# Joining two parts of an attention block before the value weights: products by feature and query in place of two sets of output rows

## The chip, the core and the metric

The kernel runs on one core of a Trainium2 chip. The metric is the device time of one execution in microseconds. A core has TensorE (matrix products, into PSUM), VectorE and ScalarE (elementwise work on SBUF and PSUM), GpSimd (elementwise work on SBUF) and SyncE, which issues the transfers. The engines run their own instruction streams in order and meet at semaphores.

## The reference, cut to what matters

Two attention layers over 4096 rows of 256 features, each followed by a layer norm. The change lies in the second one, where `neuron_states` is the first layer's result (called x1 below):

```python
def _L1_gnn_ref(neuron_states, adjacency, Wq, Wk, Wv):
    q = neuron_states @ Wq.T
    k = neuron_states @ Wk.T
    v = neuron_states @ Wv.T
    mask = adjacency.T
    scores = jnp.where(mask, q @ k.T, NEG)
    attn = jax.nn.softmax(scores, axis=1)
    attn = jnp.where(mask, attn, 0.0)
    return attn @ v

x = _layernorm(x + _L0_gnn_ref(adj, x, ...), axis=-1)
x = _layernorm(x + _L1_gnn_ref(x, adj, ...), axis=-1)
```

## The kernel before

**Tiles and steps.** Both layers are cut into 8 blocks of 512 queries (QB), and the 4096 keys into 16 pairs of chunks of 128 (PAIRS). One step handles one pair of one block, so each layer has 128 steps (STEPS) and the kernel 256 (TOTAL), with a lead-in of 20 steps for scores that run ahead (LEAD). Every engine walks through the same steps in a function `step(t)` of its own, and the order of calls in it is written out by hand. No planner moves anything.

**A pair's way.** TensorE computes the pair's scores into two of three rotating PSUM banks (`scores`, line 811), 20 steps ahead. VectorE adds the mask on the way into an SBUF slot (`mask_scores`, line 1366) and keeps a running maximum by key position (`running_max`, line 1382). When a block's maximum is known it is transposed, reduced and spread over the bank `ps_m` (`max_transposes`, line 942; `set_max`; `max_broadcast`, line 948), and VectorE subtracts `ps_m` from the scores (`shift_scores`, line 1418) two steps before the pair's products. ScalarE takes the exponential (line 1195) and rounds it to a high part (`probs_high`, through the helper in line 1117). GpSimd subtracts the high part to get the low one (line 736). All products are done in such high and low parts, three products for one.

**The second layer's turned products.** There the probabilities are multiplied by the rows of x1 first, giving features by queries in two PSUM banks (`turned`, line 983: 12 products 512 wide a step). At the end of a block these are split into high (`turned_high`, ScalarE) and low (`turned_low`, VectorE, through the helper in line 1311), written to a buffer of the queries' splits (`turned_split`), and multiplied by the value weights `w_ev` (`out_product`, also line 811: 6 products 258 wide for a tile of 128 queries, two tiles a step). `out_rows_of` then divides by the row's total and adds the residual (line 1504), and the layer norm follows.

**The first block of the second layer is in two parts.** Some of its rows of x1 come late, since the first layer's last blocks are still being closed. The early part (EARLY, part 8) is steps 128 to 139, the late part (part 9) steps 140 to 143 (LATE is 140), each with a maximum of its own and PSUM banks of its own; the late part's maximum includes the early one. The early part's turned products are split at steps 139 and 140 and multiplied by `w_ev` in steps 142 and 143, and `early_rows_of` keeps them in `accs`, weighted by the exponential of the difference of the maxima (`early_factor`, one value a query row). The late part's go the same way in steps 144 to 146; `out_rows_of` adds the two in `accs` (line 1494) and goes on from there. Parts 10 to 16 are whole blocks: their low halves come one step after the end and their out products in the two steps behind that.

**Order around the change.** Step t on TensorE is: turned products, maximum broadcast, out products, queries, maximum transposes, scores of the pair 20 steps ahead. A bank of the three is filled again only when `bank_done` says that VectorE has read it, in the order that `Banks` numbers. SyncE loads two steps ahead and stores rows from `accs` behind `normed`.

Of the kernel before, what the change touches and what calls it, by code (L numbers as in the profile page):

```python
# [5 lines left out]
F32 = mybir.dt.float32  # L6
# [171 lines left out]
def outs_at(step):  # L178

    for k in range(2):  # L180
        s = ended_at(step, 2 + k)
        if s is not None and EARLY < s < PARTS - 1:
            return s, 2 * k
        if step == LATE + 2 + k:
            return EARLY, 2 * k
    return None
# [68 lines left out]
def adj_resnorm(nc, a, out):  # L255
    banks = Banks()

    with ExitStack() as ctx:
# [29 lines left out]
        max_rows = place("max_rows", [P, QT, P], F32, [run_one_at])  # L288
        accs_at = top[0]
        accs = place("accs", [P, QT, W], F32)  # L290
        w_v = place("w_v", [P, 2, H, D], F32R, [accs_at])
        ebuf = place("ebuf", [P, QT * D], F32)
# [12 lines left out]
        late_max = place("late_max", [P, QT], F32)  # L305
        max_diff = place("max_diff", [P, QT], F32)
        early_factor = place("early_factor", [P, QT], F32)
        dot_diff = place("dot_diff", [P, 2, QT], F32)
# [95 lines left out]
        out_taken = sem("out_taken")  # L404
        out_summed = sem("out_summed")
        x_added = sem("x_added")
# [90 lines left out]
        def turned_split(s):  # L497

            return q_split[:, 1 if s == EARLY else s % 2]

# [306 lines left out]
        def _(pe):  # L807
# [130 lines left out]
            def max_transposes(s):  # L938
                pe.wait_ge(run_set, s + 1)
                wait_past(pe, shifted, FIRST[s])  # L940
                for j in range(QT):
                    last = nc.tensor.transpose(ps_m[:, j * P:(j + 1) * P], run_one[:, j * P:(j + 1) * P], ident[:])  # L942
                last.then_inc(t1_mm, 1)
# [43 lines left out]
            def turned_waits(g):  # L987
                s = part_of(g)
                if g < LATE:
                    pe.wait_ge(rows_hi, g - STEPS + 1)  # L990
                    pe.wait_ge(in_lo[g % RING], 16 * ((g - STEPS) // RING + 1))
                    if g < STEPS + RING:
                        pe.wait_ge(ring_columns, 2 * (g - STEPS) + 2)
                elif g < STEPS + PAIRS:
                    pe.wait_ge(rows_lo, g - LATE + 1)
                else:
                    pe.wait_ge(in_v[g % RING], 16 * (g // RING + 1))
                pe.wait_ge(p_lo, g + 1)
                if g == FIRST[s]:
                    if s < EARLY + 2:  # L1000
                        pe.wait_ge(acc_out, 2 * BLOCKS - 1 + s - EARLY)
                    else:
                        pe.wait_ge(o_lo, 2 * (s - 1 - EARLY))

# [12 lines left out]
            def out_product(s, j):  # L1017
                if s == EARLY and j == 0:
                    pe.wait_ge(in_w1v, 16)
                    pe.wait_ge(w_out_columns, 2)  # L1020
                if s < PARTS - 1:
                    pe.wait_ge(o_lo, 2 * (s - EARLY) + 2)
                else:
                    pe.wait_ge(o_lo, 2 * (s - EARLY) + 2 + j // 2)
                dst = free_bank("out", s, j)
                split_mm(dst[:, 0:W], lambda k, h: turned_split(s)[:, k, h, j * P:(j + 1) * P],
                         lambda k, h: w_ev[:, k, h]).then_inc(bank_mm, 1)

            def last_out_products():

                s = PARTS - 1
                for h in range(H):
                    for j in range(QT):
                        if h == 0 and j == 0:
                            pe.wait_ge(o_lo, 2 * (s - EARLY) + 1)
                            pe.wait_ge(shifted, TOTAL)
                        if h == 1:
                            pe.wait_ge(o_lo, 2 * (s - EARLY) + 2 + j // 2)
# [76 lines left out]
        def _(act):  # L1115
# [34 lines left out]
            def turned_high(s):  # L1150
                act.wait_ge(pv_mm, END[s])
                if s == EARLY:
                    act.wait_ge(bank_mm, banks.number("scores", STEPS + 2 * PAIRS - 1, 1) + 1)
                elif s == EARLY + 1:
                    act.wait_ge(bank_mm, banks.number("out", EARLY, QT - 1) + 1)
                for h in range(H):
                    copy(turned_split(s)[:, 0, h], turned(s)[:, h]).then_inc(o_hi, 1)

            def early_factors():
                act.wait_ge(max_diff_set, 1)  # L1160
                nc.scalar.activation(early_factor[:], max_diff[:], ACT.Exp).then_inc(factor_set, 1)

# [62 lines left out]
            def step(t):  # L1225
# [17 lines left out]
                s = ended_at(t, 0)  # L1243
                if s is not None and EARLY < s < PARTS - 1:
                    turned_high(s)
                for p in shifted_at(t):
                    if p != g:
                        exp_pair(p)
# [22 lines left out]
                if b is not None and BLOCKS <= b < 2 * BLOCKS - 1:  # L1271
                    norm(b)
                if t == LATE - 1:
                    turned_high(EARLY)

# [33 lines left out]
        def _(dve):  # L1309
# [77 lines left out]
            def set_max(s):  # L1387
# [17 lines left out]
                if s < BLOCKS:  # L1405
# [3 lines left out]
                                            ALU.subtract).then_inc(diff_set, 1)  # L1409
                elif s == EARLY + 1:  # L1410
                    nc.vector.tensor_tensor(max_diff[:], row_max[:], late_max[:], ALU.subtract).then_inc(max_diff_set, 1)

# [59 lines left out]
            def turned_low(s):  # L1472
                for h in range(H):
                    dve.wait_ge(o_hi, 2 * (s - EARLY) + h + 1)
                    low(turned_split(s)[:, 1, h], turned(s)[:, h], turned_split(s)[:, 0, h]).then_inc(o_lo, 1)

            def early_rows_of(j):

                n = banks.number("out", EARLY, j)
                dve.wait_ge(bank_mm, n + 1)  # L1480
                if j == 0:
                    dve.wait_ge(factor_set, 1)
                    dve.wait_ge(out_rows, 16 * BLOCKS)
                nc.vector.tensor_scalar(accs[:, j, 0:W], bank(n)[:, 0:W], early_factor[:, j:j + 1], None, ALU.mult
                                        ).then_inc(bank_done, 1)

            def out_rows_of(s, j):
# [112 lines left out]
            def last_turned_low():  # L1600
                s = PARTS - 1
                for h in range(H):
                    dve.wait_ge(o_hi, 2 * (s - EARLY) + h + 1)
                    for part in (slice(0, 2 * P), slice(2 * P, QB)):
# [19 lines left out]
            def step(t):  # L1624
# [16 lines left out]
                if outs_at(t):  # L1641
                    part, tile = outs_at(t)
                    for j in (tile, tile + 1):
                        if part == EARLY:
                            early_rows_of(j)
                        else:
                            out_rows_of(part, j)
                if s is not None and not max_first:
# [102 lines left out]
```

## Time and profile before

| | us |
|---|---|
| median of 3 runs | 1633.9 |
| lowest, highest run | 1633.13, 1636.44 |
| the profiled execution | 1634.27 |
| its span, first to last instruction | 1632.5 |

The mean granted TensorE clock of the profiled execution was 0.999 of full speed (2.4 GHz). Times in the timelines are counted from the span's start. The profile gives each instruction's duration, the idle time of its engine before it, and the instruction of another engine that ended that idle time (the releaser). Matmuls overlap one another in their pipeline, so the distance from one start to the next is their cost and not their duration.

### The profile page before, as it was taken

How to read it: one execution, taken by the hardware profiler on the slowest of the kernel's cores; microseconds unless marked ns; L12 is line 12 of the kernel's file. 1: busy time of each engine (PE TensorE's matmuls, PEld its weight loads, DVE VectorE, ACT ScalarE, POOL GpSimd, SP SyncE). 2: the span in 40 equal slices, each digit the busy share in tenths (PEclk: the TensorE clock that was granted, in tenths of full speed). 3: DMA queues.
4: the chain of work that ended last, by engine and by line, in shares of the span. 5: the costliest groups of instructions: out<-in, count | busy, mean ns of one | idle time of the engine just before them, and what ended most of it. 6: DMA issues, size and time to landing. Idle time of an engine off the chain costs nothing.

```text
span 1632.5 us, 23061 instructions
## 1 busy us (share of the span) xinstructions
PE 1613.0 (99%) x8884; PEld 1387.8 (85%) x8884; DVE 1250.0 (77%) x1680; ACT 898.5 (55%) x1001; POOL 695.2 (43%) x332
## 2 busy tenths in 40 slices
PE   8999999999999999999999999999999999999997
PEld 6889999899999989998889887788888888888876
DVE  6777787787877878788798978867676776867873
ACT  4336454655556555556655565455556555555554
POOL 5004344444444434344444534334444443444466
PEclk9999999999999999999999999999999999999999
DMA  9445445554536455465434565343434334343344
GB/s 260 137 153 152 136 115 139 162 143 122 176 111 169 136 162 148 131 187 155 150 124 158 179 205 165 99 136 111 131 107 132 120 117 128 105 138 114 123 142 155
DMA packets 186028, 233.90 MB, mean 143 GB/s; under 512 B 75328, under 2 KB 145856, under 8 KB 185920
## 3 DMA queue, kind: packets, MB, share of 16 engines
q1 hardware_dynamic: 185920, 232.43, 47.0%
q8 instruction: 71, 1.16, 0.3%
q14 instruction: 37, 0.30, 0.1%
HBM read 182.03 MB, written 33.59 MB: 132 GB/s over the span
## 4 chain that ended last, share of the span: by engine, by line
PE 92%; DVE 6%; issue 1%; ACT 1%; DMA 0%; SPq 0%; POOLq 0%; POOL 0%; ACTq 0%; DVEq 0%
PE ps_s L811 47%; PE ps_acc L983 21%; PE ps_acc L959 7%; PE ps_acc L961 7%; PE ps_acc L960 7%; PE ps_s L836 1%; DVE slots L1366 1%; DVE run L1382 1%; DVE slots L1418 1%; PE ps_s L942 0%; DMA xslab<-in_x_dram 0%; PE ps_s L948 0%; DVE keys_lo L1311 0%; DVE ebuf L1445 0%; DVE accs L1504 0%
## 5 line engine op out<-in xcount | busy, mean ns | idle before, releaser
L736 POOL TENSOR_TENSOR probs_lo<-slots,probs_hi 128x1024 fp32r<-128x1024 f32 x256 | 644.8, 2521 | 908.3 <-ACT probs_hi L1117 908.1
L811 PE MATMUL ps_s<-q_split,keys_hi 128*128 128x512 f32 x2048 | 645.2, 396 | 5.1 <-DVE accs L1504 1.4
L1195 ACT ACTIVATE slots<-slots 128x1024 f32<-128x1024 f32 x256 | 271.3, 1060 | 562.9 <-DVE slots L1418 562.8
L1366 DVE TENSOR_TENSOR slots<-ps_s,mask 128x512 f32<-128x512 f32 x512 | 345.8, 687 | 203.4 <-PE ps_s L811 200.3
L811 PEld LDWEIGHTS ps_s<-q_split,keys_hi 128*128 128x128 f32 x2048 | 371.9, 188 | 86.4 <-DVE q_split L1311 7.3
L811 PE MATMUL ps_s<-q_split,keys_lo 128*128 128x512 f32 x1024 | 403.7, 394 | 0.0
L983 PE MATMUL ps_acc<-probs_hi,vring 128*128 128x512 f32 x1024 | 321.7, 395 | 0.5 <-issue 0.5
L1418 DVE TENSOR_TENSOR slots<-slots,ps_s 128x1024 f32<-128x1024 f32 x256 | 308.9, 1210 | 8.2 <-PE ps_s L948 8.1
L1382 DVE TENSOR_TENSOR run<-run,slots 128x1024 f32<-128x1024 f32 x220 | 309.0, 1404 | 0.9
L959 PE MATMUL ps_acc<-vring,probs_hi 128*128 128x258 f32 x1024 | 291.2, 284 | 0.0
L961 PE MATMUL ps_acc<-vring,probs_lo 128*128 128x258 f32 x1024 | 290.0, 283 | 0.0
L960 PE MATMUL ps_acc<-vring,probs_hi 128*128 128x256 f32 x1024 | 289.0, 282 | 0.0
L1117 ACT ACTIVATE probs_hi<-slots 128x1024 fp32r<-128x1024 f32 x256 | 271.2, 1059 | 17.3 <-PE ps_acc L983 10.6
L1117 ACT ACTIVATE mask<-adj 128x1024 bf16<-128x1024 uint8 x256 | 267.0, 1043 | 4.1 <-DMA adj<-in_adj_dram 4.1
L983 PEld LDWEIGHTS ps_acc<-probs_hi,vring 128*128 128x128 f32 x1024 | 191.9, 188 | 45.9 <-issue 1.1
L811 PEld LDWEIGHTS ps_s<-q_split,keys_lo 128*128 128x128 f32 x1024 | 192.5, 188 | 44.2
L983 PE MATMUL ps_acc<-probs_lo,vring 128*128 128x512 f32 x512 | 202.0, 394 | 0.0
L960 PEld LDWEIGHTS ps_acc<-vring,probs_hi 128*128 128x128 f32 x1024 | 194.8, 190 | 5.5
L959 PEld LDWEIGHTS ps_acc<-vring,probs_hi 128*128 128x128 f32 x1024 | 193.1, 189 | 6.0 <-issue 1.1
L961 PEld LDWEIGHTS ps_acc<-vring,probs_lo 128*128 128x128 f32 x1024 | 194.2, 190 | 0.0
L983 PEld LDWEIGHTS ps_acc<-probs_lo,vring 128*128 128x128 f32 x512 | 96.2, 188 | 23.2
L1311 DVE TENSOR_TENSOR q_split<-ps_s,q_split 128x512 fp32r<-128x512 f32 x48 | 30.9, 686 | 53.7 <-ACT q_split L1117 53.7
(156 smaller groups left out, 883.8 us busy)
## 6 DMA issues: line engine op xcount, KB each, us to landing
vring<-v_kept SPq DMA_DIRECT2D x128, 514.0 KB, 3.5
vring<-rows_kept SPq DMA_DIRECT2D x112, 512.0 KB, 3.3
adj<-in_adj_dram SPq DMA_DIRECT2D x64, 256.0 KB, 3.8
v_kept<-vring SPq DMA_DIRECT2D x16, 514.0 KB, 3.6
rows_max<-in_L_gnn_masked_x_dram SPq DMA_DIRECT2D x16, 512.0 KB, 4.6
rows_kept<-vring SPq DMA_DIRECT2D x16, 512.0 KB, 4.0
xslab<-in_x_dram SPq DMA_DIRECT2D x8, 512.0 KB, 9.1
e_kept<-ebuf SPq DMA_DIRECT2D x8, 512.0 KB, 3.7
```

Source lines behind the costliest of these rows:

```text
L736: nc.gpsimd.tensor_tensor(probs_lo[:, SLOT[g]], pair_slot(g), f32(probs_hi[:, g % RING]), ALU.subtract).then_inc(p_lo, 1)
L811: last = nc.tensor.matmul(dst, lhs(i, h), rhs(j, h), start=n == 0, stop=n == len(terms) - 1)
L959: nc.tensor.matmul(acc[:, j, 0:W], hi, v[:, 0:W], start=first, stop=False, skip_group_check=True)
L960: nc.tensor.matmul(acc[:, j, 0:D], hi, v[:, W:ROW], start=False, stop=False, skip_group_check=True)
L961: return nc.tensor.matmul(acc[:, j, 0:W], lo, v[:, 0:W], start=False, stop=final, skip_group_check=True)
L983: last = nc.tensor.matmul(dst, rows, probs, start=g == FIRST[s] and par == 0 and k == 0, stop=g == END[s] - 1 and par == 1 and k == 2, ski ...
L1117: return nc.scalar.activation(dst, src, ACT.Copy, **kw)
L1195: nc.scalar.activation(pair_slot(g), pair_slot(g), ACT.Exp).then_inc(exped, 1)
L1311: return nc.vector.tensor_tensor(dst, src, f32(hi_half), ALU.subtract)
L1366: nc.vector.tensor_tensor(slots[:, SLOT[g], par * QB:(par + 1) * QB], bank(n), mask[:, place % 2, par], ALU.add).then_inc(bank_done, 1)
L1382: nc.vector.tensor_tensor(most[:], most[:], pair_slot(g), ALU.max).then_inc(run_step, 1)
L1418: nc.vector.tensor_tensor(s, s, by, ALU.subtract).then_inc(shifted, 1)
```

## The change

The early part's turned products are no longer split and multiplied by `w_ev`. The early maximum is kept from `ps_m` as it stands there, spread over all partitions, and the late one is subtracted from it in the same form; its exponential is a factor for each query along the free axis. VectorE multiplies the early products by it into `early_product`, which lies where `accs` lies, adds the late part's products to that, and the sum is split once (`turned_high` and `turned_low` of part 9) and multiplied by `w_ev` once, in steps 146 and 147. `splits(s)` counts the splits from part 9 on, where the count began with part 8. `turned_split(s)` becomes `q_split[:, s % 2]`, the same buffer for part 9 as before. `keep_early_max` and `set_max_diff` stand on VectorE behind the first shift of steps 135 and 138; the other three calls stand at the end of steps 140, 144 and 145. On ScalarE `turned_high` of part 9 stands behind the high probabilities of step 144. Left out below: the renumbered waits of `o_lo` and `o_hi`, and the placing of tensors and semaphores.

```diff
 def outs_at(step):
     for k in range(2):
         s = ended_at(step, 2 + k)
-        if s is not None and EARLY < s < PARTS - 1:
+        if s is not None and EARLY + 1 < s < PARTS - 1:
             return s, 2 * k
-        if step == LATE + 2 + k:
-            return EARLY, 2 * k
+        if ended_at(step, 3 + k) == EARLY + 1:
+            return EARLY + 1, 2 * k
...
+        early_product = place("early_product", [P, H, QB], F32, [accs_from])
...
             def max_transposes(s):
                 pe.wait_ge(run_set, s + 1)
                 wait_past(pe, shifted, FIRST[s])
+                if s == EARLY + 1:
+                    pe.wait_ge(max_kept, 1)
...
                 if g == FIRST[s]:
                     if s < EARLY + 2:
                         pe.wait_ge(acc_out, 2 * BLOCKS - 1 + s - EARLY)
+                    elif s == EARLY + 2:
+                        pe.wait_ge(early_out, 2)
                     else:
-                        pe.wait_ge(o_lo, 2 * (s - 1 - EARLY))
+                        pe.wait_ge(o_lo, 2 * splits(s - 1))
...
             def turned_high(s):
-                act.wait_ge(pv_mm, END[s])
-                if s == EARLY:
-                    act.wait_ge(bank_mm, banks.number("scores", STEPS + 2 * PAIRS - 1, 1) + 1)
-                elif s == EARLY + 1:
-                    act.wait_ge(bank_mm, banks.number("out", EARLY, QT - 1) + 1)
-                for h in range(H):
-                    copy(turned_split(s)[:, 0, h], turned(s)[:, h]).then_inc(o_hi, 1)
+                if s == EARLY + 1:
+                    act.wait_ge(product_set, 2)
+                else:
+                    act.wait_ge(pv_mm, END[s])
+                for h in range(H):
+                    src = early_product[:, h] if s == EARLY + 1 else turned(s)[:, h]
+                    copy(turned_split(s)[:, 0, h], src).then_inc(o_hi, 1)
             def early_factors():
                 act.wait_ge(max_diff_set, 1)
-                nc.scalar.activation(early_factor[:], max_diff[:], ACT.Exp).then_inc(factor_set, 1)
+                nc.scalar.activation(ebuf[:, 0:QB], ebuf[:, 0:QB], ACT.Exp).then_inc(factor_set, 1)
...
                 s = ended_at(t, 0)
-                if s is not None and EARLY < s < PARTS - 1:
+                if s is not None and EARLY + 1 < s < PARTS - 1:
                     turned_high(s)
+                if ended_at(t, 1) == EARLY + 1:
+                    turned_high(EARLY + 1)
...
-                if t == LATE - 1:
-                    turned_high(EARLY)
...
-                elif s == EARLY + 1:
-                    nc.vector.tensor_tensor(max_diff[:], row_max[:], late_max[:], ALU.subtract).then_inc(max_diff_set, 1)
...
-            def early_rows_of(j):
-                n = banks.number("out", EARLY, j)
-                dve.wait_ge(bank_mm, n + 1)
-                if j == 0:
-                    dve.wait_ge(factor_set, 1)
-                    dve.wait_ge(out_rows, 16 * BLOCKS)
-                nc.vector.tensor_scalar(accs[:, j, 0:W], bank(n)[:, 0:W], early_factor[:, j:j + 1], None, ALU.mult
-                                        ).then_inc(bank_done, 1)
+            def keep_early_max():
+                nc.vector.tensor_copy(ebuf[:, 0:QB], ps_m).then_inc(max_kept, 1)
+            def set_max_diff():
+                dve.wait_ge(max_kept, 1)
+                nc.vector.tensor_tensor(ebuf[:, 0:QB], ebuf[:, 0:QB], ps_m, ALU.subtract).then_inc(max_diff_set, 1)
+            def keep_early_product():
+                dve.wait_ge(pv_mm, LATE)
+                dve.wait_ge(factor_set, 1)
+                dve.wait_ge(out_rows, 16 * BLOCKS)
+                for h in range(H):
+                    nc.vector.tensor_tensor(early_product[:, h], turned(EARLY)[:, h], ebuf[:, 0:QB], ALU.mult).then_inc(early_out, 1)
+            def add_late_product():
+                dve.wait_ge(pv_mm, STEPS + PAIRS)
+                dve.wait_ge(early_out, 2)
+                for h in range(H):
+                    nc.vector.tensor_tensor(early_product[:, h], early_product[:, h], turned(EARLY + 1)[:, h], ALU.add
+                                            ).then_inc(product_set, 1)
             def out_rows_of(s, j):
...
-                if s == EARLY + 1:
-                    dve.wait_ge(bank_done, banks.number("out", EARLY, j) + 1)
-                    nc.vector.tensor_tensor(accs[:, j, 0:W], accs[:, j, 0:W], bank(n)[:, 0:W], ALU.add).then_inc(out_summed, 1)
-                    dve.wait_ge(out_summed, j + 1)
-                    product, total = accs[:, j, 0:D], accs[:, j, D:D + 1]
...
+                if t == STEPS + 7:
+                    keep_early_max()
+                if t == LATE - 2:
+                    set_max_diff()
...
-                if part is not None and EARLY <= part < PARTS - 1:
+                if part is not None and EARLY + 1 < part < PARTS - 1:
                     turned_low(part)
+                if t == LATE:
+                    keep_early_product()
+                if t == STEPS + PAIRS:
+                    add_late_product()
+                if t == STEPS + PAIRS + 1:
+                    turned_low(EARLY + 1)
```

## Rows read from the trace of the kernel before

**Rows 1.** The head of the profile page: the span, and each engine's busy time.

```profile
span 1632.5 us, 23061 instructions
...
PE 1613.0 (99%) x8884; PEld 1387.8 (85%) x8884; DVE 1250.0 (77%) x1680; ACT 898.5 (55%) x1001; POOL 695.2 (43%) x332
```

**Rows 2.** Waits of TensorE over the span: total us, times, longest us.

```profile
PE ps_s L811 <- DVE accs L1504: 1.4, 1, 1.4
...
PE ps_s L942 <- DVE slots L1418: 0.9, 2, 0.5
```

**Rows 3.** TensorE's timeline, 985 to 1040 us: start, duration, instruction, idle before, releaser.

```profile
997.07 1.69 PE L811 MATMUL ps_s<-w_ev,q_split 128*128 128x258 f32 x12
...
998.59 0.62 PE L811 MATMUL ps_s<-q_split,keys_hi 128*128 128x512 f32 x2
...
1001.38 0.63 PE L983 MATMUL ps_acc<-probs_hi,vring 128*128 128x512 f32 x2
...
1004.18 1.60 PE L811 MATMUL ps_s<-w_ev,q_split 128*128 128x258 f32 x12
...
1005.62 0.63 PE L811 MATMUL ps_s<-q_split,keys_hi 128*128 128x512 f32 x2
...
1008.42 0.63 PE L983 MATMUL ps_acc<-probs_hi,vring 128*128 128x512 f32 x2
...
1018.24 0.63 PE L811 MATMUL ps_s<-q_split,keys_hi 128*128 128x512 f32 x2
...
1021.17 0.74 PE L811 MATMUL ps_s<-q_split,keys_hi 128*128 128x512 f32 x2 [1.38 <-DVE accs L1504]
...
1022.67 0.63 PE L983 MATMUL ps_acc<-probs_hi,vring 128*128 128x512 f32 x2
```

**Rows 4.** VectorE's timeline, the first tile of the joined part's rows.

```profile
1018.57 2.55 DVE L1504 SCALAR_TENSOR_TENSOR accs<-accs,rden,rows_max 128x256 f32<-128x256 f32 x1
```

**Rows 5.** GpSimd's timeline of the same stage.

```profile
980.67 2.81 POOL L736 TENSOR_TENSOR probs_lo<-slots,probs_hi 128x1024 fp32r<-128x1024 f32 x1 [1.19 <-ACT probs_hi L1117]
...
1000.83 2.44 POOL L736 TENSOR_TENSOR probs_lo<-slots,probs_hi 128x1024 fp32r<-128x1024 f32 x1 [5.59 <-ACT probs_hi L1117]
...
1018.45 2.39 POOL L736 TENSOR_TENSOR probs_lo<-slots,probs_hi 128x1024 fp32r<-128x1024 f32 x1 [2.22 <-ACT probs_hi L1117]
```

**Rows 6.** VectorE's timeline, the next block's first tile of rows.

```profile
1115.45 0.16 DVE L1497 TENSOR_SCALAR den<-ps_s 128x1 f32<-128x1 f32 x1 [1.70 <-PE ps_s L811]
...
1115.85 0.48 DVE L1504 SCALAR_TENSOR_TENSOR accs<-ps_s,rden,rows_max 128x256 f32<-128x256 f32 x1
```

**Rows 7.** Forms of VectorE: count, busy us, mean ns of one, idle before.

```profile
L1311 DVE TENSOR_TENSOR q_split<-ps_acc,q_split 128x512 fp32r<-128x512 f32 x16 | 10.3, 682 | 1.6 <-ACT q_split L1117 1.6
...
L1484 DVE TENSOR_SCALAR accs<-ps_s,early_factor 128x258 f32<-128x258 f32 x4 | 1.8, 483 | 1.9 <-PE ps_s L811 1.9
...
L1494 DVE TENSOR_TENSOR accs<-accs,ps_s 128x258 f32<-128x258 f32 x4 | 1.7, 418 | 2.1 <-PE ps_s L811 2.1
...
L1684 DVE COPY wlq_t<-ps_acc 128x512 f32<-128x512 f32 x1 | 0.7, 691 | 5.1 <-PE ps_acc L817 5.1
```

**Rows 8.** VectorE's timeline in the steps around the late part's products.

```profile
976.34 0.69 DVE L1366 TENSOR_TENSOR slots<-ps_s,mask 128x512 f32<-128x512 f32 x1 [0.58 <-PE ps_s L811]
...
986.93 1.28 DVE L1311 TENSOR_TENSOR q_split<-ps_acc,q_split 128x512 fp32r<-128x512 f32 x2
...
989.33 1.21 DVE L1418 TENSOR_TENSOR slots<-slots,ps_s 128x1024 f32<-128x1024 f32 x1
...
1012.58 1.28 DVE L1311 TENSOR_TENSOR q_split<-ps_acc,q_split 128x512 fp32r<-128x512 f32 x2
```

**Rows 9.** Forms of ScalarE, in the same columns.

```profile
L1195 ACT ACTIVATE slots<-slots 128x1024 f32<-128x1024 f32 x256 | 271.3, 1060 | 562.9 <-DVE slots L1418 562.8
...
L1117 ACT ACTIVATE q_split<-ps_acc 128x512 fp32r<-128x512 f32 x18 | 9.8, 589 | 7.9 <-PE ps_acc L983 6.6 <-PE ps_s L811 1.1
```

**Rows 10.** SyncE's queue: the store of the last first-layer rows.

```profile
940.87 0.43 SPq L626 DMA_DIRECT2D x_rows<-accs  x1
```

More of the change, by code:

```diff
@@ L288, in adj_resnorm @@
         max_rows = place("max_rows", [P, QT, P], F32, [run_one_at])
-        accs_at = top[0]
+        accs_from = top[0]
         accs = place("accs", [P, QT, W], F32)
-        w_v = place("w_v", [P, 2, H, D], F32R, [accs_at])
+        w_v = place("w_v", [P, 2, H, D], F32R, [accs_from])
+        early_product = place("early_product", [P, H, QB], F32, [accs_from])
         ebuf = place("ebuf", [P, QT * D], F32)
@@ L305, in adj_resnorm @@
         late_max = place("late_max", [P, QT], F32)
-        max_diff = place("max_diff", [P, QT], F32)
-        early_factor = place("early_factor", [P, QT], F32)
         dot_diff = place("dot_diff", [P, 2, QT], F32)
@@ L404, in adj_resnorm @@
         out_taken = sem("out_taken")
-        out_summed = sem("out_summed")
+        max_kept = sem("max_kept")
+        early_out = sem("early_out")
+        product_set = sem("product_set")
         x_added = sem("x_added")
@@ L497, in turned_split, with splits @@
         def turned_split(s):
-            return q_split[:, 1 if s == EARLY else s % 2]
+            return q_split[:, s % 2]
+        def splits(s):
+            return s - EARLY - 1
         def block_rows(t, b):
@@ L1017, in out_product @@
             def out_product(s, j):
-                if s == EARLY and j == 0:
+                if s == EARLY + 1 and j == 0:
                     pe.wait_ge(in_w1v, 16)
@@ L1021, in out_product @@
                 if s < PARTS - 1:
-                    pe.wait_ge(o_lo, 2 * (s - EARLY) + 2)
+                    pe.wait_ge(o_lo, 2 * splits(s) + 2)
                 else:
-                    pe.wait_ge(o_lo, 2 * (s - EARLY) + 2 + j // 2)
+                    pe.wait_ge(o_lo, 2 * splits(s) + 2 + j // 2)
                 dst = free_bank("out", s, j)
@@ L1034, in last_out_products @@
                         if h == 0 and j == 0:
-                            pe.wait_ge(o_lo, 2 * (s - EARLY) + 1)
+                            pe.wait_ge(o_lo, 2 * splits(s) + 1)
                             pe.wait_ge(shifted, TOTAL)
                         if h == 1:
-                            pe.wait_ge(o_lo, 2 * (s - EARLY) + 2 + j // 2)
+                            pe.wait_ge(o_lo, 2 * splits(s) + 2 + j // 2)
                         if h == 0 and j < SBANKS:
@@ L1473, in turned_low @@
                 for h in range(H):
-                    dve.wait_ge(o_hi, 2 * (s - EARLY) + h + 1)
-                    low(turned_split(s)[:, 1, h], turned(s)[:, h], turned_split(s)[:, 0, h]).then_inc(o_lo, 1)
-            def early_rows_of(j):
-                n = banks.number("out", EARLY, j)
-                dve.wait_ge(bank_mm, n + 1)
-                if j == 0:
-                    dve.wait_ge(factor_set, 1)
-                    dve.wait_ge(out_rows, 16 * BLOCKS)
-                nc.vector.tensor_scalar(accs[:, j, 0:W], bank(n)[:, 0:W], early_factor[:, j:j + 1], None, ALU.mult
-                                        ).then_inc(bank_done, 1)
+                    dve.wait_ge(o_hi, 2 * splits(s) + h + 1)
+                    src = early_product[:, h] if s == EARLY + 1 else turned(s)[:, h]
+                    low(turned_split(s)[:, 1, h], src, turned_split(s)[:, 0, h]).then_inc(o_lo, 1)
+            def keep_early_max():
[15 more added lines that the diff above has]
+                                            ).then_inc(product_set, 1)
             def out_rows_of(s, j):
@@ L1602, in last_turned_low @@
                 for h in range(H):
-                    dve.wait_ge(o_hi, 2 * (s - EARLY) + h + 1)
+                    dve.wait_ge(o_hi, 2 * splits(s) + h + 1)
                     for part in (slice(0, 2 * P), slice(2 * P, QB)):
@@ L1643, in step @@
                     for j in (tile, tile + 1):
[L1644 to L1647, printed above, removed]
+                        out_rows_of(part, j)
                 if s is not None and not max_first:
```

## The prediction

> **What bounds the kernel now.** The page comes first: TensorE is busy 1613.0 us of a span of 1632.5 us [rows 1], so an edit pays when it shortens TensorE's own stream or takes away one of its waits. A busy share over the span says nothing of a stage, so the table of TensorE's waits is read next. Two rows of it lie at the place of the change: 1.4 us behind line 1504, the closing of the rows of the block in question, and two waits of 0.9 us together behind line 1418, the shift of the scores [rows 2]. Then TensorE's own timeline of that stage [rows 3]. Each step of the second layer is 12 turned products (line 983) and 12 score products (line 811), each 512 wide. Where the steps carry products with the value weights, a row "w_ev,q_split" of 12 products stands between the two. The early part's two such rows start at 997.07 and 1004.18; the products behind them start at 998.59 and 1005.62. They hold TensorE for 998.59 - 997.07 = 1.52 us and 1005.62 - 1004.18 = 1.44 us.
>
> The same timeline gives the price of the wait, which is more than the idle time beside it. An undisturbed set of 12 score products runs from 998.59 to the next turned product at 1001.38: 2.79 us. (A whole step without out products is 1005.62 - 998.59 - 1.44 = 5.59 us.) The set behind the joined part's first out products runs from 1018.24 to 1022.67, with the stall of 1.38 us ahead of 1021.17: 4.43 us. The stall therefore costs 4.43 - 2.79 = 1.64 us. Its releaser is VectorE's normalising of the first tile, `accs<-accs,rden,rows_max`, which took 2.55 us [rows 4]. GpSimd's subtraction of the probabilities started at 1018.45, 0.12 us before it, and ran 2.39 us [rows 5]. In the next block the same line takes its product from PSUM, and there the instruction takes 0.48 us [rows 6].
>
> **The change, part by part.** *Removed from TensorE:* the early part's 24 products with the value weights, 1.52 + 1.44 = 2.96 us. They stand in TensorE's stream with no wait around them in the rows, so all of it is on the path.
>
> *Removed from VectorE:* four weightings of 483 ns, four sums of 418 ns and the early part's two low halves of 682 ns [rows 7]: 1.93 + 1.67 + 1.36 = 4.97 us. VectorE is not the bound, so this counts for nothing by itself. But the tile closing of line 1504 no longer reads `accs`; it reads the product from the bank, as in the next block. There VectorE had waited 1.70 us for TensorE, then closed the tile within 0.88 us, from 1115.45 to 1115.85 + 0.48 = 1116.33 [rows 6]. In the joined part two out products end one score half (2.79 / 2 = 1.4 us) before the bank of the first is wanted again. Chains of 0.9 us fit in; the chain with 2.55 us did not. I take the stall as gone: 1.64 us.
>
> The Trainium skill, "SBUF — State Buffer", "Who interferes with whom", says that a VectorE instruction with two SBUF inputs contends with a GpSimd instruction that reads SBUF, and that the second one to issue waits to the end of the first. By that rule the trace agrees (2.55 us against 0.48 us), and one edit is spoken against: the joined part's low halves get both inputs from SBUF, where one was in PSUM. With the rule they end up to 2.4 us later and the sum is the same as long as the slack found below holds; without it, the sum is the same outright.
>
> *Added to VectorE:* a 512-wide copy of the early maximum out of PSUM (step 135), a 512-wide subtraction (step 138, for a 4-wide one), two products (step 140), two sums (step 144). All read PSUM. The nearest rows are the copy out of PSUM at 691 ns and the subtraction with one operand in PSUM at 682 ns [rows 7]; the products and sums have the latter's shape, so I take 0.69 us each, about 0.60 us from start to start. Not one of them is in the trace as such: below, the 258-wide sum out of PSUM, 418 ns [rows 7]; above, an instruction blocked as in [rows 4], 2.55 us. Six times 0.6 us is 3.6 us, less than the 4.97 us that go.
>
> What hides them is VectorE's idle time. In step 138 it still waits 0.58 us for TensorE at 976.34 [rows 8], so the subtraction in front of that wait moves little; the copy of step 135 is three steps of 5.6 us ahead of its reader. From 976.34 on VectorE hardly pauses up to the shift at 989.33, which releases the transposes of step 141: one of the two waits of line 1418. Here the two products of step 140 take the place of the two low halves at 986.93, as many and of the same kind. I cost it at nothing, and the 0.5 us stall stays. If the cover is gone, each added 0.6 us falls on TensorE here.
>
> *Added to and moved on ScalarE:* the exponential of the early difference is 512 wide where it was 4. It lies between 0.59 us (a 512-wide copy) and 1.06 us (a 1024-wide exponential) [rows 9], and I take 0.6 us, as the 512-wide row is the nearest in size: 0.4 us more. Behind it in order stand one mask, one exponential and the probabilities, for which GpSimd starts at 980.67 and takes 2.81 us rather than 2.4 [rows 5]: it stood behind VectorE's work already, so I take the 0.4 us as swallowed there; else GpSimd would end 0.4 us later, a VectorE instruction held behind it with it, and the stall of step 141 would grow by 0.4 us. Two high copies of the early part, 1.18 us, go away.
>
> *Moved waits.* The next block's first products waited for the early low halves; now they wait for the products of step 140, which end at the same time, about 988, against a start at 1005.5. These products wait for the store of the last first-layer rows, which SyncE issued at 940.87 [rows 10], 46 us earlier. No DMA is added or moved.
>
> *The late part's chain grows by a hand-over:* sums on VectorE, high copies on ScalarE, low halves on VectorE, then the out products one step later. Before, its low halves began at 1012.58 [rows 8]; with 2.96 us taken out, the sums begin near 1009.6 and end at 1010.8. ScalarE needs 1.2 us: 1012.0. Behind the sums VectorE does step 145 (two masks, shift, running maximum, 3.5 us), so the low halves begin near 1014.4 and end at 1015.6; blocked once by GpSimd (2.4 us), at 1018.0. TensorE wants them at 1008.42 - 2.96 + 2 x 5.59 + 2.79 = 1019.4 [rows 3]. Slack: 3.8 us free, 1.4 us blocked. ScalarE's wait for the sums holds the mask and the exponential behind it by about 1 us; the masks are needed a step later. Cost: nothing.
>
> *Sum:* 2.96 + 1.64 = 4.60 us. The profiled execution took 1634.27 us (span 1632.5 us), so 1629.7 us by it. The median of the runs is 1633.9 us, 0.4 us lower: 1629.3 us. TensorE is busy for 99% of the span, so what its stream loses here is not given back to a wait later [rows 1].
>
> **The rivals.** *A. The stall stays in step 146, and only the products are saved.* The out products are two, the scores want the first's bank 1.4 us later, and anything that keeps VectorE from the first tile restores the wait. For: the joined part's low halves, with two SBUF inputs as in [rows 4], may be held by GpSimd and push VectorE's next step back. Against: [rows 6], where VectorE stood ready 1.70 us ahead in the same order of work. Time: 1633.9 - 2.96 = 1630.9 us.
>
> *B. VectorE's tight stretch before 989.33 takes the added work.* For: its shift releases TensorE already. If the subtraction and the longer exponential arrive there, the stall grows by 0.6 to 1.0 us; with a further block by GpSimd, 2.4 us more is possible. Time: 1629.3 + 0.6 = 1629.9 to 1629.3 + 3.4 = 1632.7 us. Against: the idle 0.58 us at 976.34 lies between.
>
> *C. The freed slots are given back before the next block.* TensorE reaches that block's first products at 1008.42 - 2.96 = 1005.5. The low probabilities for it come from the GpSimd instruction that starts at 1000.83 and takes 2.44 us [rows 5]: ready at 1003.3, slack 2.2 us. A GpSimd instruction held behind VectorE for more than that would cost the excess: held for a whole maximum (1.2 us), still nothing; for two, 0.2 us. Time: 1629.3 to 1629.5 us. It is part of the main case's range.
>
> *D. Slower: the three hand-overs come too late for the out products of step 146.* TensorE stops there in order, with all scores behind. The slack is 3.8 us, so the whole gain is eaten from 3.8 + 4.6 = 8.4 us of lateness on. If ScalarE's wait makes it miss a step, the low halves miss another and GpSimd blocks them once, the lateness is 2 x 5.59 + 2.4 = 13.6 us, and the time 1629.3 + 13.6 - 3.8 = 1639.1 us. For: ScalarE and VectorE both wait in order, with masks and exponentials behind the waiting instruction. Against: VectorE stood idle for TensorE on both sides of such work, 0.58 us at 976.34 and 1.70 us at 1115.45 [rows 6, 8], so a delay is made up for within a step or two.
>
> **How the numbers follow.** Main case with C: 0.64. A: 0.17. B: 0.13 (half of it, up to 1630.6, is faster still). D: 0.06. A difference of 0.2%, 3.3 us, is about what a measurement of this kernel can tell from no change; the main case is 4.6 us or 0.28%. Faster: 0.64 less 0.06 for noise, plus 0.06 of B = 0.64. Same: A's 0.17, 0.06 and 0.07 of B, 0.06 of the main case, and 0.01 of D's edge = 0.31. Slower: 0.05. The predicted time is 1629.3 us. The range reaches below to 1627.8 (the 0.5 us stall gone too, with 1 us for the spread of runs) and above to 1632.2, which holds A and most of B; main case alone: 1628.3 to 1630.4.
>
> **What would show it.** 24 fewer 258-wide products; the rows between broadcast and scores in steps 142 and 143 gone, and the stage from the broadcast to the next block's first product 2.96 us shorter. No wait of TensorE behind line 1504's successor, four tile closings at 0.48 us. The added VectorE rows near 0.69 us. The stall behind line 1418 still near 0.5 us; over 1 us would mean B. A TensorE wait on the joined low halves would mean D. What would make the prediction wrong is a new TensorE wait of over 1.3 us in steps 135 to 147.

## The result, and the profile after

The changed kernel took 1629.51 us, the median of 8 runs (1628.73 to 1631.04), beside 1633.73 us for the kernel before, 8 runs (1633.13 to 1636.44). The ratio is 0.9971, with a 95% interval of 0.9963 to 0.998. That is 4.2 us, or 0.26%, by the medians and 0.29% by the ratio: a small gain, but the interval lies wholly below 1, so it is clear of the spread of runs. The forecast was 1629.3 us.

The head of the page of the changed kernel answers to [rows 1]. The span is 4.0 us shorter, and there are 24 products fewer on TensorE:

```profile
span 1628.5 us, 22997 instructions
...
PE 1611.0 (99%) x8860; PEld 1385.9 (85%) x8860; DVE 1242.9 (76%) x1675; ACT 897.4 (55%) x999; POOL 696.1 (43%) x332
```

TensorE's waits of the changed kernel (total us, times, longest us) answer to [rows 2]. The wait behind the closing of the rows (then line 1504, now 1519) is gone from the table. The two waits behind the shift (now line 1425) stand as before, at 0.9 us. The first row is work of the lead-in:

```profile
PE ps_s L816 <- DVE keys_lo L1320: 1.7, 2, 1.1
...
PE ps_s L949 <- DVE slots L1425: 0.9, 2, 0.5
```

TensorE's timeline of the changed kernel, from the transposes of step 137 to the first turned product (now line 990) of step 148, answers to [rows 3]. The columns are start, duration, instruction, idle before it and releaser:

```profile
966.99 0.60 PE L949 MATMUL ps_s<-ident,run_one 128*128 128x128 f32 x4
...
990.77 0.63 PE L949 MATMUL ps_s<-ident,run_one 128*128 128x128 f32 x4 [0.49 <-DVE slots L1425]
...
997.13 0.71 PE L816 MATMUL ps_s<-q_split,keys_hi 128*128 128x512 f32 x2
...
999.99 0.63 PE L990 MATMUL ps_acc<-probs_hi,vring 128*128 128x512 f32 x2
...
1005.58 0.63 PE L990 MATMUL ps_acc<-probs_hi,vring 128*128 128x512 f32 x2
...
1019.52 1.60 PE L816 MATMUL ps_s<-w_ev,q_split 128*128 128x258 f32 x12
...
1020.96 0.62 PE L816 MATMUL ps_s<-q_split,keys_hi 128*128 128x512 f32 x2
...
1023.76 0.63 PE L990 MATMUL ps_acc<-probs_hi,vring 128*128 128x512 f32 x2
...
1030.76 0.63 PE L990 MATMUL ps_acc<-probs_hi,vring 128*128 128x512 f32 x2
```

Behind the broadcast of step 142 the scores follow at once, at 997.13, where "w_ev,q_split" started at 997.07 before. The next block's first product starts at 1005.58 against 1008.42. The scores behind the first out products take 1023.76 - 1020.96 = 2.80 us, where they took 4.43 us. From 966.99 to 1030.76 the stage lasts 63.77 us. The same stage of the kernel before has these two ends:

```profile
966.95 0.60 PE L942 MATMUL ps_s<-ident,run_one 128*128 128x128 f32 x4
...
1035.31 0.63 PE L983 MATMUL ps_acc<-probs_hi,vring 128*128 128x512 f32 x2
```

It lasted 68.36 us there, so the stage gained 4.59 us. Below, every kernel is also judged by the length of this stage, since the profiled executions agree in it far better than whole runs do (63.77, 63.76 and 63.76 us in three executions of the changed kernel).

VectorE's timeline of the changed kernel has the instructions that were added, and answers to [rows 4, 6, 8]:

```profile
951.54 0.68 DVE L1486 COPY ebuf<-ps_s 128x512 f32<-128x512 f32 x1
...
974.75 0.68 DVE L1490 TENSOR_TENSOR ebuf<-ebuf,ps_s 128x512 f32<-128x512 f32 x1
...
976.37 0.69 DVE L1375 TENSOR_TENSOR slots<-ps_s,mask 128x512 f32<-128x512 f32 x1 [0.35 <-PE ps_s L816]
...
987.02 1.28 DVE L1498 TENSOR_TENSOR early_product<-ps_acc,ebuf 128x512 f32<-128x512 f32 x2
...
989.41 1.21 DVE L1425 TENSOR_TENSOR slots<-slots,ps_s 128x1024 f32<-128x1024 f32 x1
...
992.37 0.43 DVE L1413 COPY max_rows<-row_max 128x512 f32<-128x512 f32 x1
...
1008.65 1.28 DVE L1504 TENSOR_TENSOR early_product<-early_product,ps_acc 128x512 f32<-128x512 f32 x2
...
1014.25 1.29 DVE L1320 TENSOR_TENSOR q_split<-early_product,q_split 128x512 fp32r<-128x512 f32 x2
...
1020.84 0.48 DVE L1519 SCALAR_TENSOR_TENSOR accs<-ps_s,rden,rows_max 128x256 f32<-128x256 f32 x1
```

The subtraction of step 138 ate into the idle time ahead of 976.37, which shrank from 0.58 to 0.35 us, and the instructions behind it stand where they stood. The closing of the first tile takes 0.48 us, and GpSimd's next instruction, below, started 0.16 us behind it. In [rows 4, 5] GpSimd started ahead of the closing, so this row alone does not tell whether the operand or the order freed it; the run sum_in_bank below does. ScalarE's and GpSimd's rows of the changed kernel answer to [rows 5, 9]. ScalarE first:

```profile
977.44 0.62 ACT L1170 ACTIVATE ebuf<-ebuf 128x512 f32<-128x512 f32 x1
...
1009.96 1.16 ACT L1126 ACTIVATE q_split<-early_product 128x512 fp32r<-128x512 f32 x2 [0.17 <-DVE early_product L1504]
```

and GpSimd in the same execution:

```profile
981.12 2.44 POOL L741 TENSOR_TENSOR probs_lo<-slots,probs_hi 128x1024 fp32r<-128x1024 f32 x1 [1.60 <-ACT probs_hi L1126]
...
1000.91 2.43 POOL L741 TENSOR_TENSOR probs_lo<-slots,probs_hi 128x1024 fp32r<-128x1024 f32 x1 [5.60 <-ACT probs_hi L1126]
...
1015.47 2.43 POOL L741 TENSOR_TENSOR probs_lo<-slots,probs_hi 128x1024 fp32r<-128x1024 f32 x1 [3.17 <-ACT probs_hi L1126]
...
1021.00 2.43 POOL L741 TENSOR_TENSOR probs_lo<-slots,probs_hi 128x1024 fp32r<-128x1024 f32 x1 [3.11 <-ACT probs_hi L1126]
```

The wide exponential took 0.62 us. GpSimd started 0.45 us later than before (981.12 against 980.67) and ended at 983.56 against 983.48: the delay was swallowed. ScalarE waited 0.17 us for the sums.

### The profile page after: what moved, and what is told of

Same layout as the page of the kernel before. It is cut to its first block, busy times and chain, and to the rows that moved or that the text cites. A ratio compares the mean times of both kernels' runs of the same rounds, so it can differ in the third digit from the quotient of the medians.

```text
span 1628.5 us, 22997 instructions
## 1 busy us (share of the span) xinstructions
PE 1611.0 (99%) x8860; PEld 1385.9 (85%) x8860; DVE 1242.9 (76%) x1675; ACT 897.4 (55%) x999; POOL 696.1 (43%) x332
## 4 chain that ended last, share of the span: by engine, by line
PE 94%; DVE 4%; DMA 1%; issue 1%; ACT 0%; POOL 0%; POOLq 0%; ACTq 0%; DVEq 0%
PE ps_s L816 48%; PE ps_acc L990 21%; PE ps_acc L966 7%; PE ps_acc L968 7%; PE ps_acc L967 7%; PE ps_s L841 1%; DMA adj<-in_adj_dram 1%; DVE slots L1375 1%; DVE slots L1425 1%; DVE run L1391 1%; PE ps_s L949 0%; PE ps_s L955 0%; DMA vring<-rows_kept 0%; PE ps_acc L829 0%; DVE ebuf L1459 0%
```

## The experiments

Each was run beside the kernel before on the same chip: the first four rows on one chip, the next three on a second, the last two on a third. The stage is the one from the transposes of step 137 to the first turned product of step 148, read from the one profiled execution of each run.

| run | median us | before, median us | ratio, 95% interval | stage us |
|---|---|---|---|---|
| after_again | 1629.38 | 1633.94 | 0.9974 (0.9963 to 0.9985) | 63.76 |
| idle_products | 1632.06 | 1633.94 | 0.9989 (0.998 to 0.9997) | 66.63 |
| sum_in_bank | 1631.36 | 1633.94 | 0.9988 (0.998 to 0.9997) | 66.67 |
| copied_rows | 1630.72 | 1633.94 | 0.998 (0.997 to 0.9989) | 65.18 |
| products_later | 1629.30 | 1634.06 | 0.9968 (0.9956 to 0.9979) | 64.30 |
| products_twice | 1630.26 | 1634.06 | 0.9979 (0.997 to 0.9987) | 65.08 |
| high_later | 1629.96 | 1634.06 | 0.9975 (0.9966 to 0.9985) | 63.71 |
| products_142 | 1628.69 | 1634.11 | 0.9966 (0.9954 to 0.9978) | 63.09 |
| after_third | 1628.96 | 1634.11 | 0.9969 (0.9958 to 0.998) | 63.76 |

The theory is that of the prediction: TensorE's stream lost 2.96 us of products, and a stall of 1.64 us went because an instruction of VectorE was no longer held by GpSimd. The rivals are that VectorE's relief made the time and not the products, and that the stall came from a chain too long for the banks and not from the hold.

**The changed kernel again (after_again).**

> The changed kernel itself, run beside the next three on the same chip. The two-term account (2.96 us of products and 1.64 us of stall): 4.2 to 4.6 us under the kernel before. The rival that part of the gain is a difference between chips or times of day: anything else, and then the other three runs are read against this one.

It came to 4.6 us under the kernel before by the medians, and to the same stage. The difference is not one of chips.

**The products without their use (idle_products).** The 24 products are back on TensorE alone:

```diff
+            def idle_products():
+                pe.wait_ge(in_w1v, 16)
+                pe.wait_ge(w_out_columns, 2)
+                pe.wait_ge(early_out, 2)
+                for j in range(2):
+                    split_mm(turned(EARLY)[:, j, 0:W], lambda k, h: q_split[:, 1, k, h, j * P:(j + 1) * P],
+                             lambda k, h: w_ev[:, k, h])
...
+                if t in (LATE + 2, LATE + 3):
+                    idle_products()
```

> The changed kernel with the 24 products of 258 columns put back in steps 142 and 143, on TensorE alone: their result goes to the early part's banks after VectorE has taken what they held, and nobody reads it. The two-term account: they cost again what their two rows cost before, 1.52 + 1.44 = 2.96 us, and the stall stays away, so the time is 1629.5 + 3.0 = 1632.5 us. The rival that TensorE only gains where VectorE is relieved (the removed weightings and sums, not the products, made the time): the products fill slack, and the time stays within 1 us of 1629.5 us.

TensorE's rows of steps 142 and 143 in this run:

```profile
997.06 1.67 PE L816 MATMUL ps_acc<-w_ev,q_split 128*128 128x258 f32 x12
998.57 0.63 PE L816 MATMUL ps_s<-q_split,keys_hi 128*128 128x512 f32 x2
...
1001.34 0.63 PE L990 MATMUL ps_acc<-probs_hi,vring 128*128 128x512 f32 x2
...
1004.13 1.60 PE L816 MATMUL ps_acc<-w_ev,q_split 128*128 128x258 f32 x12
1005.58 0.62 PE L816 MATMUL ps_s<-q_split,keys_hi 128*128 128x512 f32 x2
```

The stage grew by 66.63 - 63.76 = 2.87 us, and the median by 2.7 us. TensorE pays for the products although nobody waits for them. From start to start they take 1.51 + 1.45 = 2.96 us, as forecast. The stage shows 0.09 us less, because scores that stand directly behind the broadcast take longer: 999.99 - 997.13 = 2.86 us in the changed kernel, against 1001.34 - 998.57 = 2.77 us here. The first term of the sum is shown, at 2.87 us instead of 2.96 us. What is left of the gain, 68.36 - 66.63 = 1.73 us, is the stall, which the next run removes alone for 1.69 us; so VectorE's relief gave nothing besides.

**The sum left in its bank (sum_in_bank).** This is the kernel before, with one destination changed:

```diff
-                    nc.vector.tensor_tensor(accs[:, j, 0:W], accs[:, j, 0:W], bank(n)[:, 0:W], ALU.add).then_inc(out_summed, 1)
+                    nc.vector.tensor_tensor(bank(n)[:, 0:W], accs[:, j, 0:W], bank(n)[:, 0:W], ALU.add).then_inc(out_summed, 1)
                     dve.wait_ge(out_summed, j + 1)
-                    product, total = accs[:, j, 0:D], accs[:, j, D:D + 1]
```

> The kernel before with one edit: the sum of the two parts' rows is written over the late part's product in its bank instead of over the early rows, so the closing instruction has one operand in PSUM and one in SBUF. The number of instructions and their order stay. If the stall comes from GpSimd holding that instruction because both of its operands lay in SBUF: it takes 0.48 us in place of 2.55 us, TensorE's wait of 1.4 us in that stage goes, and the time is 1633.7 - 1.6 = 1632.1 us. If the stall comes from the chain of four instructions being too long for the bank: it stays, 1633.7 us, same as before.

VectorE's rows of this run, the first tile's sum and closing:

```profile
1016.87 0.43 DVE L1494 TENSOR_TENSOR ps_s<-accs,ps_s 128x258 f32<-128x258 f32 x1 [1.55 <-PE ps_s L811]
...
1017.72 0.48 DVE L1503 SCALAR_TENSOR_TENSOR accs<-ps_s,rden,rows_max 128x256 f32<-128x256 f32 x1
```

and GpSimd's instruction in the same run:

```profile
1017.58 2.41 POOL L736 TENSOR_TENSOR probs_lo<-slots,probs_hi 128x1024 fp32r<-128x1024 f32 x1 [2.23 <-ACT probs_hi L1117]
```

TensorE's scores behind the first out products, and the turned product that follows them:

```profile
1017.38 0.63 PE L811 MATMUL ps_s<-q_split,keys_hi 128*128 128x512 f32 x2
...
1020.15 0.63 PE L983 MATMUL ps_acc<-probs_hi,vring 128*128 128x512 f32 x2
```

The chain is as long as before, four instructions, and GpSimd again starts just ahead of the closing (0.14 us, as against 0.12 us in [rows 4, 5]). But the closing takes 0.48 us and TensorE's wait is gone: the scores take 2.77 us. The stage is 68.36 - 66.67 = 1.69 us shorter. The whole run gained 2.0 us by the ratio and 2.6 us by the medians, with 0.5 to 3.3 us in the interval. The hold made the stall, and the chain's length did not. 2.87 + 1.69 = 4.56 us make up the stage's 4.59 us.

**The hold put back (copied_rows).** This is the changed kernel with the joined product copied to SBUF first:

```diff
...
+                if s == EARLY + 1:
+                    nc.vector.tensor_copy(accs[:, j, 0:W], bank(n)[:, 0:W]).then_inc(rows_copied, 1)
+                    dve.wait_ge(rows_copied, j + 1)
+                    product, total = accs[:, j, 0:D], accs[:, j, D:D + 1]
```

> The changed kernel with the joined product copied from its bank to SBUF before it is closed, so that the closing instruction again has both operands in SBUF; one copy of 258 columns a tile is added on VectorE. If GpSimd's hold is what made the stall: in the changed kernel the closing would start near 1021.3 while GpSimd works from 1021.0 to 1023.4, so it ends near 1023.9, TensorE, which wants the bank at 1022.4, waits about 1.5 us, and the time is 1629.5 + 1.6 to 1.8 = 1631.1 to 1631.3 us. If the chain's length was the cause: four instructions without a hold take 1.3 us, the bank is free at 1021.8, no wait, 1629.5 us.

VectorE's closing of the first tile in this run:

```profile
1020.42 2.38 DVE L1524 SCALAR_TENSOR_TENSOR accs<-accs,rden,rows_max 128x256 f32<-128x256 f32 x1
```

GpSimd's instruction beside it:

```profile
1020.13 2.38 POOL L742 TENSOR_TENSOR probs_lo<-slots,probs_hi 128x1024 fp32r<-128x1024 f32 x1 [3.12 <-ACT probs_hi L1127]
```

and TensorE's wait for it:

```profile
1022.85 0.73 PE L817 MATMUL ps_s<-q_split,keys_hi 128*128 128x512 f32 x2 [1.21 <-DVE accs L1524]
```

The hold is back, at 2.38 us for 0.48 us, and the wait with it: 1.21 us of idle time, 1.42 us in the stage, 1.3 us by the medians. I had expected 1.6 to 1.8 us. The closing began 0.29 us behind GpSimd's start, as I had put it, but it ended 0.29 us after GpSimd did (1022.80 against 1022.51), where I had allowed 0.5 us, and TensorE came to the bank 0.1 us later than I had put it. Before the change GpSimd was only 0.12 us ahead, so there was more left to wait for. The size of this stall is a matter of tenths of a microsecond between two engines.

**Twice the work in the tight stretch (products_twice).** The two early products of step 140 are done twice:

```diff
...
+                for h in range(H):
+                    nc.vector.tensor_tensor(early_product[:, h], turned(EARLY)[:, h], ebuf[:, 0:QB], ALU.mult).then_inc(twice, 1)
+                dve.wait_ge(twice, 2)
                 for h in range(H):
```

> The changed kernel with the two early products done twice in step 140, the first pair overwritten by the second: 1.2 to 1.4 us more on VectorE in its unbroken stretch. If work there is on the path one for one: the wait in step 141 grows from 0.5 to 1.7 or 1.9 us, and the time is 1629.5 + 1.3 = 1630.8 us. If VectorE's idle time hides it: 1629.5 us.

TensorE's row at the transposes of step 141 in this run:

```profile
990.29 0.63 PE L950 MATMUL ps_s<-ident,run_one 128*128 128x128 f32 x4 [1.83 <-DVE slots L1426]
```

The wait grew from 0.49 to 1.83 us, the stage by 1.32 us, which is what the added pair takes on VectorE from start to start. In this stretch VectorE's work is on the path one for one. The whole run, 1630.26 us, lies between the two expected times and would not have told them apart. That the change put its two products exactly where two low halves had been is what kept it free of charge here.

**The early products later (products_later).** One number changes:

```diff
-                if t == LATE:
+                if t == LATE + 1:
                     keep_early_product()
```

> The changed kernel with the two early products moved from the end of VectorE's step 140 to the end of its step 141. If the rest of the wait behind the shift in step 141 (0.49 us at 990.77) is set by VectorE's unbroken stretch, of which these two products are 1.2 us: the shift ends 1.2 us sooner, the wait and the gap beside it go, 0.5 to 0.7 us less, 1628.9 us. If that wait is set by another engine (the maximum of step 140, held by GpSimd, or ScalarE): it stays, 1629.5 us.

The wait in step 141 went, as the first theory had it, but the stage became 0.54 us longer. (The whole run, 1629.30 us, can't tell this from 1629.4 us.) TensorE's row that waits in its place:

```profile
999.74 0.73 PE L990 MATMUL ps_acc<-probs_hi,vring 128*128 128x512 f32 x2 [0.96 <-DVE vring L1320]
```

VectorE's rows ahead of it:

```profile
988.66 2.40 DVE L1320 TENSOR_TENSOR vring<-vring 128x510 fp32r<-128x510 f32 x1
...
991.69 2.61 DVE L1413 COPY max_rows<-row_max 128x512 f32<-128x512 f32 x1
...
994.22 1.27 DVE L1498 TENSOR_TENSOR early_product<-ps_acc,ebuf 128x512 f32<-128x512 f32 x2
...
999.00 0.68 DVE L1320 TENSOR_TENSOR vring<-vring 128x510 fp32r<-128x510 f32 x1
```

and GpSimd's instructions beside them:

```profile
988.08 2.43 POOL L741 TENSOR_TENSOR probs_lo<-slots,probs_hi 128x1024 fp32r<-128x1024 f32 x1 [5.20 <-ACT probs_hi L1126]
...
991.59 2.42 POOL L741 TENSOR_TENSOR probs_lo<-slots,probs_hi 128x1024 fp32r<-128x1024 f32 x1 [1.09 <-ACT probs_hi L1126]
```

The expectation failed because it asked only what the 1.2 us would free. With them out of the way VectorE came to the low halves of the x1 rows and to the copy of the maximum while GpSimd was at work, and each ended only behind GpSimd's instruction: 2.40 and 2.61 us. In the changed kernel the same copy, at 992.37, took 0.43 us. Then came the products, and the next low halves of the x1 rows ended too late for step 143.

**The products behind those low halves (products_142).** The same edit with `LATE + 2`.

> The changed kernel with the two early products at the end of VectorE's step 142. Moved to the end of step 141 they freed the shift of step 141 but made the low halves of the rows for step 143 late, with a new wait of 0.96 us, since VectorE's instructions between had come under GpSimd's work. If that wait came from the 1.2 us of the products in front of those low halves: with the products behind them it goes, the wait of 0.5 us in step 141 stays gone, and the stage from step 137's transposes to the first product of step 148 takes 63.8 - 0.5 = 63.2 to 63.3 us; 1628.9 us in the run, hard to tell from 1629.4 us. If the two instructions held by GpSimd (2.40 and 2.61 us) are enough to make them late: a wait of up to 1 us stays, 63.8 us or more.

> The changed kernel itself beside the run above, for the difference on one chip: 1629.4 us, and 63.8 us in the stage.

TensorE's row at the transposes of step 141 has no wait, and none follows in the stage:

```profile
990.31 0.60 PE L949 MATMUL ps_s<-ident,run_one 128*128 128x128 f32 x4
```

VectorE's rows of the same low halves and the same copy in this run:

```profile
989.53 2.41 DVE L1320 TENSOR_TENSOR vring<-vring 128x510 fp32r<-128x510 f32 x1
...
992.57 2.60 DVE L1413 COPY max_rows<-row_max 128x512 f32<-128x512 f32 x1
```

Both are held as long as in products_later. So the two holds alone do not make TensorE wait in step 143; it took the 1.2 us of the products in front of the next low halves as well.

The stage took 63.09 us beside 63.76 us: 0.67 us less. The whole runs differ by 0.3 us, inside their spread, so the better version is shown in the stage and not in the time of a run.

**The late part's chain, one ScalarE step later (high_later).**

```diff
-                if ended_at(t, 1) == EARLY + 1:
-                    turned_high(EARLY + 1)
...
+                if t == STEPS + PAIRS + 1:
+                    turned_high(EARLY + 1)
```

> The changed kernel with the joined part's high copies moved from the middle of ScalarE's step 144 to the end of its step 145, a delay of the late part's chain by about 6 us. The account with slack: the low halves then end near 1019, still at or ahead of the start of the out products at 1019.5, and VectorE's next masks and the closing of the first tile come late by 0 to 1 us; the time is 1629.5 to 1630.5 us. The rival that the three hand-overs are already tight: TensorE waits for the low halves by most of the delay, 1632 us or more.

The joined low halves in this run, on VectorE:

```profile
1015.08 3.10 DVE L1320 TENSOR_TENSOR q_split<-early_product,q_split 128x512 fp32r<-128x512 f32 x2 [1.61 <-ACT q_split L1126]
```

and the GpSimd instruction that held them:

```profile
1014.60 2.43 POOL L741 TENSOR_TENSOR probs_lo<-slots,probs_hi 128x1024 fp32r<-128x1024 f32 x1 [3.20 <-ACT probs_hi L1126]
```

Counted from the transposes of step 137, ScalarE's copies began 5.3 us later (1014.43 - 966.13 = 48.3 against 1009.96 - 966.99 = 43.0). The low halves then ended at 1018.18, held for 1.8 us by GpSimd: 3.5 us later than in the changed kernel, counted in the same way, and 0.5 us ahead of the out products, which start at 1018.66 in this execution. The stage is 63.71 us: nothing lost.

## Why the prediction was right

**The removed products (2.96 us).** They cost 2.87 us when put back alone. The step held, and the size was 0.09 us high: the products take 2.96 us, but the scores that move up to the broadcast take 0.09 us more there, which the prediction had at nothing.

**The stall (1.64 us).** It went with the hold alone, in the kernel before, for 1.69 us. The cause that the prediction read from two rows is shown: the same order and number of instructions stalls TensorE or not by where one operand lies.

**The added work.** The copy and the subtraction took 0.68 us each, and the products and sums 1.28 us a pair, where I took 0.69 us each. The exponential took 0.62 us (0.6 us). That it cost nothing is shown by the stage, and by products_twice for the place where it would not have. The stall that was to stay at 0.5 us stayed, at 0.49 us.

**The late chain.** Forecast: sums at 1009.6, low halves from 1014.4 to 1015.6, out products at 1019.4. Measured: 1008.65, 1014.25 to 1015.54, 1019.52. The sums came 0.95 us sooner than forecast, and the slack was 3.98 us for 3.8 us. GpSimd did not hold these low halves in the changed kernel: they fell into its pause, which ended at 1015.47. The prediction had left open whether GpSimd would hold them. In high_later GpSimd was at work ahead of them and held them, with 3.10 us for the pair, and the slack covered it. The rule of the Trainium skill ("SBUF — State Buffer", "Who interferes with whom"), by which a VectorE instruction with two SBUF inputs contends with a GpSimd instruction that reads SBUF, agrees with this.

**The rivals.** A is excluded by the rows at 1020.84 and 1020.96; all four closings took 0.48 to 0.49 us. B did not happen, but its mechanism is real: 1.32 us in products_twice. C: GpSimd's low probabilities were ready at 1003.34 for 1005.58, a slack of 2.2 us, as worked out. D did not happen in the changed kernel, nor with the low halves 3.5 us later in high_later; where it would begin was not tried. In the sum of chances under "Same" the prediction names a 0.06 of B that its 0.31 rightly leaves out, since it stands under "Faster".

**The end.** The stage gained 4.59 us, the profiled span 4.0 us. Up to the stage the two executions stand alike (966.99 and 966.95); behind it the changed kernel's takes 1628.5 - 1030.76 = 597.7 us against 1632.5 - 1035.31 = 597.2 us. In after_again that tail was 1627.0 - 1029.88 = 597.1 us. The profile shows where that difference lies. Counted from the stage's end, TensorE keeps step in the three executions to 0.07 us for 581 us. Then, in the changed kernel's first execution alone, it waited for a load of rows of x1, and was 0.5 us behind the other two from there on:

```profile
1612.81 0.74 PE L990 MATMUL ps_acc<-probs_hi,vring 128*128 128x512 f32 x2 [0.23 <-DMA vring<-rows_kept]
```

The longer of two such waits in idle_products:

```profile
1616.92 0.73 PE L990 MATMUL ps_acc<-probs_hi,vring 128*128 128x512 f32 x2 [1.02 <-DMA vring<-rows_kept]
```

There and in sum_in_bank, with 1.3 and 1.6 us of it, the tails are 599.1 and 599.3 us, and the profiled executions are 2.3 and 2.5 us above the medians of their runs. Since sum_in_bank is the kernel before with one edit, such waits occur without the change too. Why a load comes late in some executions stays open.

**How close it was.** That the stage's 4.59 us meets the forecast 4.60 us is partly luck: the first term was 0.09 us high and the second 0.05 us low. The run of 1629.51 us beside the forecast 1629.3 us is within the spread too: the same kernel gave 1629.38 and 1628.96 us in the two later series.

## What to carry to other kernels

Where TensorE is the bound, price an edit by what leaves its stream from start to start, and by each stall from the set of products it lengthens, not from the idle time printed beside it (1.64 us for 1.38 us here). Look at the operands of the instruction that releases a stall: with both in SBUF, GpSimd may hold it for a whole instruction (2.55 us for 0.48 us here). Leaving one operand in PSUM was worth 1.69 us in sum_in_bank, with the chain as long as before. Moving work out of a tight stretch also moves what follows it, possibly under GpSimd's next instruction, so follow the rows behind the gap as well.

## What was not expected

A copy of the maximum with a single SBUF input took 0.43 us in the changed kernel and, beside GpSimd, 2.61 us in products_later and 2.60 us in products_142. So it is not only instructions with two SBUF inputs that are held. The Trainium skill ("SBUF — State Buffer", "Who interferes with whom") says that copies whose operands meet certain conditions can run in a two-port mode and then contend with GpSimd too. The trace agrees with it as to the hold; which mode the copy ran in, no run here shows.
